# Two expert tiles at a time: pairs in one PSUM bank, and a 48-row remainder filled to 128 rows

## The chip, the cores and the metric

The kernel runs on one core of one Trainium2 chip. The core has five engines with queues of their own: TensorE (PE in the rows), VectorE (DVE), ScalarE (ACT), GpSimd (POOL) and SyncE (SP), and they meet at semaphores. The metric is the device time of one execution in microseconds, and lower is better. Before and after are each a median of several executions.

## The reference

4096 tokens of width 256 (x is 128 x 32 x 256) go through two layers. Each has a stage with adapters and a routed feed-forward stage. What is changed here is the routed stage of layer 0. Every token takes its 2 best of 8 experts, and an expert has 176 hidden columns:

```python
probs = jax.nn.softmax(router_logits.astype(jnp.float32), axis=-1)
topk_w, topk_idx = jax.lax.top_k(probs, K)            # K = 2 of E = 8
topk_w = topk_w / jnp.sum(topk_w, axis=-1, keepdims=True)
...
g = jnp.einsum('bsh,ehi->besi', x, Wg)                # h 256, i 176
u = jnp.einsum('bsh,ehi->besi', x, Wu)
h = jax.nn.silu(g) * u
y = jnp.einsum('besi,eih->besh', h, Wd)
out = jnp.einsum('bse,besh->bsh', combine.astype(x.dtype), y)
```

The layer before it (a dense feed-forward with adapters per sequence) and the layer behind it (a projection and a mixture with low-rank experts) are not touched.

## The kernel before

The program has three phases, and each ends with all engines meeting. Phase 1 computes the dense layer, routes the tokens and makes a list of tiles: the pairs (token, expert) are sorted by expert and cut into tiles of 128 tokens that have one expert each. There are at most NT = 72 tiles, and `turn_experts` and `tile_tokens` say which expert and which tokens each has. Phase 2 (`phase_2`, L843 to L1095) computes the experts tile by tile. It is where the change lies. Phase 3 gathers the results y for each token and computes layer 1.

All products are made in three passes from a high and a low part of each operand (`mm3`, L103 to L108), so every operand is split: ScalarE casts the high part, VectorE subtracts it for the low one. A tile n of phase 2 goes through these steps:

- **gather**, GpSimd, L1083: an indirect transfer of the 128 tokens' rows from h to `xg`, one of 8 rooms (RX). In between GpSimd splits a piece of phase 3's weights (L1067, L1069), one for every two tiles; SyncE loads the pieces.
- **turn_x**, TensorE, L920: two transposes into the bank `px[n % 2]`; **split_x**: ScalarE L981 and VectorE L1015 make `xh` and `xl`.
- **gate_up**, L106 to L108 to `pg[n % 2]`: 6 matmuls of 352 columns (gate and up of 176 side by side).
- **silu**, ScalarE L986, and **hidden**, VectorE L1019: silu(gate) x up to `hid`, which is 256 wide, its columns from 176 on being zero (L1043).
- **turn_hidden**, L934: two transposes to `ph[n % 2]`; **split_hidden**, L991 and L1024: `hh` and `hl`.
- **down**, to `py[n % 2]`: 3 matmuls of 256 columns over the first 128 hidden rows, and 3 over the remaining 48 (`dwh`, `dwl`, an array of 48 rows for all experts, loaded and split at the phase's start, L907, L1003 and L1057).
- **take_y**, VectorE L1030: to `yb`, of which SyncE stores 128 KB (L897).

The eight PSUM banks are used up by two each of px, pg, ph and py, and the SBUF rings have four rooms. Each engine runs its steps in the order that is written for it, and TensorE's order staggers the tiles: gate_up(n), turn_x(n+2), down(n-2), turn_hidden(n-1). TensorE's 72 tiles are written out one by one; the other four engines run `over_turns`: a first turn of 8 tiles, a hardware loop over turns and a last one. The expert of a tile is a register on TensorE, read as a word of eight experts for each turn (`word`, L944) and taken apart for each tile (`of_expert`).

Of the kernel before, what the change touches and what calls it, by code (L numbers as in the profile page):

```python
# [841 lines left out]

def phase_2(nc, A, big, signals):  # L843

    wh, wl, mh, ml, ident = (big[n] for n in ("wh", "wl", "mh", "ml", "ident_f"))
    RX, R4 = UNROLL, 4
    cf_iota = big["cf"][:, 2:2 + E]
    with ExitStack() as memory:
        m = Mem(nc, memory, signals, "p2")
        sp_passed, dve_passed, pool_passed, pe_passed = (  # L850
            big[n] for n in ("sp_passed", "dve_passed", "pool_passed", "pe_passed"))
        tokens = [m.sb(f"tokens{n}", [P, UNROLL // 2], U32) for n in range(2)]
        xg = m.sb("xg", [P, RX, D])
        xh, xl = (big[n][:, :, :].rearrange("p k (n d) -> p (k n) d", d=D) for n in ("xh", "xl"))
        hid = m.sb("hid", [P, R4, 2 * P])
        hh, hl = m.sb("hh", [P, R4, 2 * P], F32R), m.sb("hl", [P, R4, 2 * P], F32R)
        yb = m.sb("yb", [P, R4, D])
        draw = m.sb("draw", [IMR, E * D])
        dwh, dwl = m.sb("dwh", [IMR, E * D], F32R), m.sb("dwl", [IMR, E * D], F32R)
# [4 lines left out]
        px, pg, ph, py = ([m.pb(f"{n}{i}", [P, G]) for i in range(2)] for n in ("px", "pg", "ph", "py"))  # L864

        (x_turned, x_hi, x_lo, gu_done, s_done, hu_done, h_turned, h_hi, h_lo, y_done, y_taken, tokens_copied,
         piece_hi, piece_lo, down_in, down_hi, down_lo, hid_zero, placed) = (m.sem(n) for n in (
             "x_turned x_hi x_lo gu_done s_done hu_done h_turned h_hi h_lo y_done y_taken tokens_copied "
# [3 lines left out]
        y_stored = [m.sem(f"y_stored{n}") for n in range(R4)]  # L872

        def over_turns(eng, body):

            body(0, True, False)
            with eng.Fori(1, TURNS - 1) as i:
                body(i, False, False)
            body(TURNS - 1, False, True)

        def steps(i, first, last):

            for j in range(UNROLL + (2 if last else 0)):
                yield j, i * UNROLL + j

        def runs(j, lag, first, last):

            return not (first and j < lag) and not (last and j - lag >= UNROLL)

        with nc.Block() as block:  # L890
            @block.sync
            def _(sp):
                def body(i, first, last):
                    for j, n in steps(i, first, last):
                        if runs(j, 2, first, last):
                            reach_then(sp, y_taken, n - 1, sp_passed)
                            sp.dma_start(A["y"][bass.ds((n - 2) * P, P), :], yb[:, (j - 2) % R4, :]).then_inc(  # L897
                                y_stored[(j - 2) % R4], 16)
                        if j % 2 == 1 and j < UNROLL and not last:
                            q = i * PIECES + j // 2  # L900
                            reach_then(sp, piece_lo, q + 1, sp_passed)
                            load_piece(q + PIECES, j // 2)

                def load_piece(q, room):
                    sp.dma_start(stage[:, room, :], A["w1"][:, bass.ds(q * P1W, P1W)]).then_inc(piece_in[room], 16)

                sp.dma_start(draw[:, :], A["wd2"]).then_inc(down_in, 16)  # L907
                for q in range(PIECES):
                    load_piece(q, q)
                over_turns(sp, body)  # L910
                for n in range(R4):
                    sp.wait_ge(y_stored[n], 16 * NT // R4)

            @block.tensor
            def _(pe):
                def turn_x(n):

                    pe.wait_ge(x_in[n % RX], 16 * (n // RX + 1))
                    for k in range(KD):
                        last = pe.transpose(px[n % 2][:, k * P:(k + 1) * P], xg[:, n % RX, k * P:(k + 1) * P], ident[:, :])  # L920
                    last.then_inc(x_turned, 1)

                def gate_up(n, weights):
                    pe.wait_ge(x_lo, n + 1)
                    for k in range(KD):
                        last = mm3(pe, pg[n % 2][:, 0:2 * IM],
                                   (xh[:, n % R4, k * P:(k + 1) * P], xl[:, n % R4, k * P:(k + 1) * P]),
                                   weights[k], k == 0, k == KD - 1)
                    last.then_inc(gu_done, 1)

                def turn_hidden(n):
                    pe.wait_ge(hu_done, n + 1)
                    for k in range(2):
                        last = pe.transpose(ph[n % 2][:, k * P:(k + 1) * P], hid[:, n % R4, k * P:(k + 1) * P], ident[:, :])  # L934
                    last.then_inc(h_turned, 1)

                def down(n, weights):
                    pe.wait_ge(h_lo, n + 1)
                    out, s = py[n % 2][:, 0:D], n % R4
                    mm3(pe, out, (hh[:, s, 0:P], hl[:, s, 0:P]), weights[0], True, False)  # L940
# [20 lines left out]
                for n in range(NT + 2):  # L961
                    if n < NT:
                        if n % UNROLL == 0:
                            experts = word(n // UNROLL)
# [1065 lines left out]
```

## Time and profile before

| | us |
|---|---|
| median of 3 runs | 1293.06 (1288.55 to 1293.57) |
| the profiled execution | 1293.51 |
| its span | 1291.6 |
| TensorE busy | 1187.7 (92%) |
| VectorE busy | 705.4 (55%) |
| ScalarE busy | 442.4 (34%) |
| GpSimd busy | 436.7 (34%) |

Phase 2 lies between 511 and 708 us of the span. A timeline gives instructions in order of time: start, duration, engine, line and operation, output and inputs, and in square brackets how long the engine sat idle before it and what ended that. The distance between two starts on TensorE is what a matmul really takes from the engine, since matmuls overlap and their durations contain the pipeline.

### The profile page before, as it was taken

How to read it: one execution, taken by the hardware profiler on the slowest of the kernel's cores; microseconds unless marked ns; L12 is line 12 of the kernel's file. 1: busy time of each engine (PE TensorE's matmuls, PEld its weight loads, DVE VectorE, ACT ScalarE, POOL GpSimd, SP SyncE). 2: the span in 40 equal slices, each digit the busy share in tenths (PEclk: the TensorE clock that was granted, in tenths of full speed). 3: DMA queues.
4: the chain of work that ended last, by engine and by line, in shares of the span. 5: the costliest groups of instructions: out<-in, count | busy, mean ns of one | idle time of the engine just before them, and what ended most of it. 6: DMA issues, size and time to landing. Idle time of an engine off the chain costs nothing. (4 is left out here: it accounts for less than half of the span.)

```text
span 1291.6 us, 18534 instructions
## 1 busy us (share of the span) xinstructions
PE 1187.7 (92%) x5842; PEld 954.5 (74%) x5842; DVE 705.4 (55%) x1533; ACT 442.4 (34%) x871; POOL 436.7 (34%) x454
## 2 busy tenths in 40 slices
PE   6999999999999983999997358999999999999997
PEld 5787878787777862888886236787878787878776
DVE  4336353544536355566664145667676767665652
ACT  4332323222232311433332134535353535352421
POOL 0213222222223120766662314343434343422232
PEclk9999999999999995899998579999999999999998
DMA  5011010000010001344443202121202021200000
GB/s 203 1 46 30 21 30 25 25 25 25 25 46 11 23 5 48 117 131 135 127 130 82 89 22 68 33 66 30 70 29 69 30 67 32 66 25 33 1 33 17
DMA packets 52153, 67.57 MB, mean 52 GB/s; under 512 B 5819, under 2 KB 44497, under 8 KB 52049
## 3 DMA queue, kind: packets, MB, share of 16 engines
q1 hardware_dynamic: 45569, 49.00, 12.0%
q0 software_dynamic: 6528, 17.83, 5.1%
q8 instruction: 34, 0.56, 0.2%
q14 instruction: 22, 0.18, 0.1%
HBM read 44.79 MB, written 22.02 MB: 52 GB/s over the span
## 5 line engine op out<-in xcount | busy, mean ns | idle before, releaser
L825 POOL TENSOR_TENSOR p_hl<-p_s,p_hh 128x512 fp32r<-128x512 f32 x64 | 84.1, 1315 | 350.2 <-ACT p_hh L583 350.2
L674 DVE TENSOR_TENSOR p_s<-p_s,p_pair 128x512 f32<-128x512 f32 x64 | 43.9, 686 | 151.3 <-ACT p_s L578 150.2
L1822 POOL TENSOR_TENSOR p_cl<-p_s,p_ch 128x512 fp32r<-128x512 f32 (+1 forms) x48 | 68.5, 1427 | 169.3 <-ACT p_ch L1536 169.2
L578 ACT ACTIVATE p_s<-p_pair 128x512 f32<-128x512 f32 x64 | 38.3, 598 | 233.8 <-PE p_pair L108 233.8
L1682 DVE TENSOR_TENSOR p_s<-p_s,p_pair 128x512 f32<-128x512 f32 (+1 forms) x96 | 65.2, 684 | 93.8 <-ACT p_s L1531 90.5
L1822 POOL TENSOR_TENSOR p_ml<-p_mx,p_mh 128x512 fp32r<-128x512 f32 (+1 forms) x48 | 66.5, 1388 | 111.6 <-ACT p_mh L1541 111.6
L106 PE MATMUL p_pair<-w_xl,w_wh 128*128 128x512 f32 x256 | 102.2, 399 | 0.0
L107 PE MATMUL p_pair<-w_xh,w_wl 128*128 128x512 f32 x256 | 101.2, 395 | 0.0
L108 PE MATMUL p_pair<-w_xh,w_wh 128*128 128x512 f32 x256 | 101.1, 395 | 0.0
L1531 ACT ACTIVATE p_s<-p_pair 128x512 f32<-128x512 f32 (+1 forms) x96 | 57.2, 596 | 107.1 <-PE p_pair L108 105.8
L1843 POOL DMA_INDIRECT w_xraw<-y,p_places x64 | 65.9, 1030 | 78.2 <-DVE p_xc L1637 64.9
L1689 DVE TENSOR_TENSOR p_s<-p_s,p_wv 128x512 f32<-128x512 f32 x96 | 80.0, 846 | 3.9 <-ACT p_wv L1524 1.5
L106 PE MATMUL p_pair<-p_ul,w_wh 128*128 128x512 f32 x192 | 78.2, 407 | 3.4 <-DVE p_s L1682 3.4
L1083 POOL DMA_INDIRECT p_xg<-h,p_tokens x72 | 71.0, 986 | 27.5 <-POOL p_tokens L1079 12.2
L106 PE MATMUL p_pair<-p_yl,w_wh 128*128 128x512 f32 x176 | 71.8, 408 | 4.0 <-DVE p_s L1682 4.0
L107 PE MATMUL p_pair<-p_uh,w_wl 128*128 128x512 f32 x192 | 75.1, 391 | 0.0
L108 PE MATMUL p_pair<-p_uh,w_wh 128*128 128x512 f32 x192 | 74.8, 390 | 0.0
L107 PE MATMUL p_pair<-p_yh,w_wl 128*128 128x512 f32 x176 | 70.4, 400 | 0.0
L108 PE MATMUL p_pair<-p_yh,w_wh 128*128 128x512 f32 x176 | 70.0, 397 | 0.0
L106 PE MATMUL p_pf<-w_wl,p_mh 128*128 128x256 f32 x192 | 58.1, 303 | 0.0
L108 PEld LDWEIGHTS p_pair<-w_xh,w_wh 128*128 128x128 f32 x256 | 48.1, 188 | 11.6
L107 PEld LDWEIGHTS p_pair<-w_xh,w_wl 128*128 128x128 f32 x256 | 48.2, 188 | 10.5
(321 smaller groups left out, 3242.0 us busy)
## 6 DMA issues: line engine op xcount, KB each, us to landing
y<-p_yb SPq DMA_DIRECT2D x72, 128.0 KB, 1.9
p_stage<-w SPq DMA_DIRECT2D x36, 121.5 KB, 2.5
w_xraw<-xT SPq DMA_DIRECT2D x8, 512.0 KB, 3.8
h<-p_rows SPq DMA_DIRECT2D x8, 512.0 KB, 3.2
p_xc<-x SPq DMA_DIRECT2D x8, 512.0 KB, 4.5
x<-p_xc SPq DMA_DIRECT2D x8, 512.0 KB, 3.0
p_yo<-x SPq DMA_DIRECT2D x8, 512.0 KB, 3.9
out<-p_yo SPq DMA_DIRECT2D x8, 512.0 KB, 3.0
```

What stands on the lines that cost most here:

```text
L106: pe.matmul(out, wh, xl, start=start, stop=False, skip_group_check=True)
L107: pe.matmul(out, wl, xh, start=False, stop=False, skip_group_check=True)
L108: return pe.matmul(out, wh, xh, start=False, stop=stop, skip_group_check=True)
L578: nc.scalar.activation(s[:, c % 2, :], pair[c % 2][0][:, :], ACT.Silu).then_inc(s_done, 1)
L674: nc.vector.tensor_tensor(s[:, c % 2, :], s[:, c % 2, :], pair[c % 2][1][:, :], ALU.mult).then_inc(h_done, 1)
L825: nc.gpsimd.tensor_tensor(hl[:, c % RING, :], s[:, c % 2, :], hh[:, c % RING, :], ALU.subtract).then_inc(h_lo, 1)
L1083: nc.gpsimd.indirect_dma_start(xg[:, j, :], None, A["h"], bass.IndirectOffsetOnAxis(ap=tokens[half][:, place:place + 1], axis=0)).then_inc ...
L1531: nc.scalar.activation(s[r(c), c % 2, i, :], up_gate(c)[0], ACT.Silu).then_inc((s0_done, s1_done)[i], 1)
L1682: V.tensor_tensor(sv, sv, up_gate(c)[1], ALU.mult).then_inc((m0_done, m1_done)[i], 1)
L1689: V.tensor_tensor(sv, sv, wv[r(c), q, i, :], ALU.mult).then_inc((c0_done, c1_done)[i], 1)
L1822: nc.gpsimd.tensor_tensor(out, a, b, ALU.subtract).then_inc(sem, 1)
L1843: nc.gpsimd.indirect_dma_start(yg[:, b, k, :], None, A["y"], bass.IndirectOffsetOnAxis(ap=places[:, at:at + 1], axis=0)).then_inc(y_in[b], 16)
```

## The change

Phase 2 works on pairs of tiles, 36 of them (NP). A step is made for both tiles of a pair before the next step begins, and on ScalarE and VectorE one instruction does both: 512 columns for x, the hidden tile and y, 2 x 176 for silu and product. `px`, `ph` and `py` are one bank each that holds both tiles, `pg` is two banks, one for each tile; there is no second set. SBUF rings have two rooms of a pair (RX is 4 pairs). On TensorE the order is now gate_up(p), down(p-2), turn_hidden(p-1), turn_x(p+2). gate_up also waits for hu_done of the pair before, and turn_x for x_lo of the pair before. In down the first 128 rows of both tiles come first, then the remainder of both. The remainder of Wd is filled with zeros on the host from 48 to 128 rows, and its load, cast and subtraction are on 128 partitions. No engine has a loop any more; the copies of token numbers (L1079) are gone, GpSimd issues the gathers straight from `tile_tokens`, and 6 pairs ahead of its first piece. SyncE stores a pair at once (256 KB).

```diff
-    RX, R4 = UNROLL, 4
+    RX, R2 = 4, 2
+    AHEAD = RX + 2
...
-        draw = m.sb("draw", [IMR, E * D])
-        dwh, dwl = m.sb("dwh", [IMR, E * D], F32R), m.sb("dwl", [IMR, E * D], F32R)
+        draw = m.sb("draw", [P, E * D])
+        dwh, dwl = m.sb("dwh", [P, E * D], F32R), m.sb("dwl", [P, E * D], F32R)
...
-        px, pg, ph, py = ([m.pb(f"{n}{i}", [P, G]) for i in range(2)] for n in ("px", "pg", "ph", "py"))
+        pg = m.pb("pg", [P, 2, G])
+        px, ph, py = (m.pb(n, [P, 2, D]) for n in ("px", "ph", "py"))
...
+                for p in range(NP):
+                    store(p)
+                    if p + PIECES < NP:
+                        sp.wait_ge(piece_lo, p + 1)
+                        load_piece(p + PIECES)
...
+                def turn_x(p):
+
+                    pe.wait_ge(x_in[p % RX], 32 * (p // RX + 1))
+                    reach(pe, x_lo, p)
+                    for n in range(2):
+                        for k in range(KD):
+                            last = pe.transpose(px[:, n, k * P:(k + 1) * P], xg[:, p % RX, n, k * P:(k + 1) * P], ident[:, :])
...
+                def gate_up(p, weights):
+                    pe.wait_ge(x_lo, p + 1)
+                    reach(pe, hu_done, p)
+                    for n in range(2):
+                        for k in range(KD):
+                            last = mm3(pe, pg[:, n, 0:2 * IM],
...
+                def down(p, weights):
+                    pe.wait_ge(h_lo, p + 1)
                     for k in range(2):
...
-                    mm3(pe, out, (hh[:, s, 0:P], hl[:, s, 0:P]), weights[0], True, False)
-                    mm3(pe, out, (hh[0:IMR, s, P:2 * P], hl[0:IMR, s, P:2 * P]), weights[1], False, True).then_inc(y_done, 1)
+                        for n in range(2):
+                            last = mm3(pe, py[:, n, :], tuple(a[:, p % R2, n, k * P:(k + 1) * P] for a in (hh, hl)),
+                                       weights[n][k], k == 0 and n == 0, k == 1)
+                    last.then_inc(y_done, 1)
...
+                        gate_up(p, [c[0] for c in chosen[p]])
+                    if p >= 2:
+                        if p == 2:
                             pe.wait_ge(down_lo, 1)
-                        down(n - 2, chosen[n - 2][1])
-                    if 1 <= n <= NT:
-                        turn_hidden(n - 1)
+                        down(p - 2, [c[1] for c in chosen[p - 2]])
+                    if 1 <= p <= NP:
+                        if p == NP:
+                            pe.wait_ge(hu_done, NP)
+                        turn_hidden(p - 1)
+                    if p + 2 < NP:
+                        turn_x(p + 2)
...
+                for p in range(NP + 2):
+                    if p < NP:
+                        hidden(p)
+                    if p >= 2:
+                        take_y(p - 2)
+                    if 1 <= p <= NP:
+                        split_hidden(p - 1)
+                    if p + 2 < NP:
+                        split_x(p + 2)
...
+                def gather(p):
+                    reach(pool, x_turned, p - RX + 1)
+                    for n in range(2):
+                        tile = 2 * p + n
+                        nc.gpsimd.indirect_dma_start(xg[:, p % RX, n, :], None, A["h"], bass.IndirectOffsetOnAxis(
+                            ap=big["tile_tokens"][:, tile:tile + 1], axis=0)).then_inc(x_in[p % RX], 16)
+
+                for p in range(NP + AHEAD):
+                    if p < NP:
+                        gather(p)
+                    if p >= AHEAD:
+                        split_piece(p - AHEAD)
```

TensorE in the middle of phase 2 before, from the x transposes of one tile to the gate and up of the next. A row is line, instruction, output and inputs, shape of the output, and the semaphores waited for; `m_mh`, `m_ml` are the weights of the experts, `p_dwh`, `p_dwl` the remainder of the down weights.

```order
L920 MATMUL p_px<-w_ident_f,p_xg 128x128 [waits p2_x_in0]
L920 MATMUL p_px<-w_ident_f,p_xg 128x128
L106 MATMUL p_py<-m_ml,p_hh 128x256 [waits p2_h_lo]
L107 MATMUL p_py<-m_mh,p_hl 128x256
L108 MATMUL p_py<-m_mh,p_hh 128x256
L106 MATMUL p_py<-p_dwl,p_hh 128x256
L107 MATMUL p_py<-p_dwh,p_hl 128x256
L108 MATMUL p_py<-p_dwh,p_hh 128x256
L934 MATMUL p_ph<-w_ident_f,p_hid 128x128 [waits p2_hu_done]
L934 MATMUL p_ph<-w_ident_f,p_hid 128x128
L954 ISA x3
L106 MATMUL p_pg<-m_ml,w_xh 128x352 [waits p2_x_lo]
```

The same place after the change, from the middle of a down to the next gate and up:

```order
L106 MATMUL p_py<-m_ml,p_hh 128x256
L107 MATMUL p_py<-m_mh,p_hl 128x256
L108 MATMUL p_py<-m_mh,p_hh 128x256
L106 MATMUL p_py<-p_dwl,p_hh 128x256
L107 MATMUL p_py<-p_dwh,p_hl 128x256
L108 MATMUL p_py<-p_dwh,p_hh 128x256
L106 MATMUL p_py<-p_dwl,p_hh 128x256
L107 MATMUL p_py<-p_dwh,p_hl 128x256
L108 MATMUL p_py<-p_dwh,p_hh 128x256
L924 MATMUL p_ph<-w_ident_f,p_hid 128x128 x4
L907 MATMUL p_px<-w_ident_f,p_xg 128x128 [waits p2_x_lo,p2_x_in0]
L907 MATMUL p_px<-w_ident_f,p_xg 128x128 x3
```

The x transposes stood between gate_up and down and now stand behind the hidden ones, eight in a row; behind them come six register instructions and a gate_up that waits for p2_hu_done and p2_x_lo.

VectorE in the middle of the first turn before (`p_hid` is the hidden tile, `w_xl` the low part of x, `p_yb` the taken y, `p_hl` the low part of the hidden tile):

```order
L1019 TENSOR_TENSOR p_hid<-p_hid,p_pg 128x176 [waits p2_s_done]
L1015 TENSOR_TENSOR w_xl<-p_px,w_xh 128x256 [waits p2_x_hi]
L1030 COPY p_yb<-p_py 128x256 [waits p2_y_done]
L1024 TENSOR_TENSOR p_hl<-p_ph,p_hh 128x256 [waits p2_h_hi]
L1019 TENSOR_TENSOR p_hid<-p_hid,p_pg 128x176 [waits p2_s_done]
```

VectorE after the change:

```order
L1010 TENSOR_TENSOR p_hid<-p_hid,p_pg 128x2x176 [waits p2_s_done]
L1019 COPY p_yb<-p_py 128x512 [waits p2_y_stored0,p2_y_done]
L1014 TENSOR_TENSOR p_hl<-p_ph,p_hh 128x512 [waits p2_h_hi]
L1005 TENSOR_TENSOR w_xl<-p_px,w_xh 128x512 [waits p2_x_hi]
L1010 TENSOR_TENSOR p_hid<-p_hid,p_pg 128x2x176 [waits p2_s_done]
```

The split of x went from the second to the last place of a round, and each row is for two tiles.

## Rows read from the trace of the kernel before

**Rows 1.** Busy time by stretch: PE, PEld, DVE, ACT, POOL, then PEclk, DMA

```profile
550.00:600.00 50.00, 50.00 (x325) 44.05 (x326) 31.43 (x83) 19.25 (x61) 31.25 (x46) 1.00 0.45 134
```

**Rows 2.** Timeline of TensorE, one tile in phase 2

```profile
560.48 0.41 PE L106 MATMUL p_pg<-m_ml,w_xh 128*128 x1
560.72 0.32 PE L107 MATMUL p_pg<-m_mh,w_xl 128*128 x1
...
561.52 0.38 PE L920 MATMUL p_px<-w_ident_f,p_xg 128*128 128x128 f32 x2
561.66 0.37 PE L106 MATMUL p_py<-m_ml,p_hh 128*128 x1
561.87 0.28 PE L107 MATMUL p_py<-m_mh,p_hl 128*128 x1
561.98 0.28 PE L108 MATMUL p_py<-m_mh,p_hh 128*128 x1
562.19 0.38 PE L106 MATMUL p_py<-p_dwl,p_hh 48*128 x1
...
562.73 0.44 PE L934 MATMUL p_ph<-w_ident_f,p_hid 128*128 128x128 f32 x2
562.93 0.41 PE L106 MATMUL p_pg<-m_ml,w_xh 128*128 x1
```

**Rows 3.** Timeline of TensorE in phase 3, eight transposes in a row

```profile
1176.13 1.03 PE L1261 MATMUL p_pf<-w_ident_f,p_xc 128*128 128x128 f32 x8
1176.92 0.48 PE L106 MATMUL p_pair<-p_yl,w_wh 128*128 128x512 f32 x1
```

**Rows 4.** The page's costliest groups: busy us, mean ns | idle before, releaser

```profile
L674 DVE TENSOR_TENSOR p_s<-p_s,p_pair 128x512 f32<-128x512 f32 x64 | 43.9, 686 | 151.3 <-ACT p_s L578 150.2
...
L1531 ACT ACTIVATE p_s<-p_pair 128x512 f32<-128x512 f32 (+1 forms) x96 | 57.2, 596 | 107.1 <-PE p_pair L108 105.8
```

**Rows 5.** Timeline of the phase's tail

```profile
697.25 0.32 PE L108 MATMUL p_pg<-m_mh,w_xh 128*128 x1
...
697.61 0.32 ACT L986 ACTIVATE p_hid<-p_pg 128x176 f32<-128x176 f32 x1 [0.60 <-PE p_pg L108]
...
698.62 0.44 PE L934 MATMUL p_ph<-w_ident_f,p_hid 128*128 128x128 f32 x2
...
699.09 0.37 ACT L991 CAST p_hh<-p_ph 128x256 fp32r<-128x256 f32 x1 [1.16 <-PE p_ph L934]
699.50 0.42 DVE L1024 TENSOR_TENSOR p_hl<-p_ph,p_hh 128x256 fp32r<-128x256 f32 x1 [0.35 <-ACT p_hh L991]
...
699.98 0.38 PE L106 MATMUL p_py<-m_ml,p_hh 128*128 x1 [0.92 <-DVE p_hl L1024]
...
704.98 0.42 DVE L1030 COPY p_yb<-p_py 128x256 f32<-128x256 f32 x1 [2.04 <-PE p_py L108]
707.62 0.40 SPq L1216 DMA_DIRECT2D p_xc<-x  x1
```

**Rows 6.** Timeline of GpSimd in phase 2, a piece and a gather

```profile
569.10 0.39 POOL L1067 CAST w_wh<-p_stage 128x243 f32 x1 [0.20 <-DMA p_stage<-w]
569.65 0.70 POOL L1069 TENSOR_TENSOR w_wl<-p_stage,w_wh 128x243 f32 x1 [0.16 <-POOL w_wh L1067]
...
571.79 0.95 POOL L1083 DMA_INDIRECT p_xg<-h,p_tokens  x1 [0.30 <-issue]
```

**Rows 7.** Busy time by stretch, the phase's start

```profile
513.00:515.00 2.00, 0.00 (x0) 0.00 (x0) 0.91 (x2) 0.00 (x0) 1.18 (x2) 0.50 1.01 184
```

**Rows 8.** Timeline of the phase's start

```profile
515.87 1.90 ACT L1003 CAST p_dwh<-p_draw 48x2048 fp32r<-48x2048 f32 x1 [7.57 <-DMA p_draw<-wd]
...
533.29 0.41 PE L106 MATMUL p_pg<-m_ml,w_xh 128*128 x1
```

**Rows 9.** Groups by line of phase 2, the table of silu

```profile
L986 ACT ACT_TABLE_LOAD x1 | 1.3, 1283 | 3.4 <-PE p_pg L108 3.4
```

**Rows 10.** Busy time by stretch, the phase's tail

```profile
700.00:706.00 6.00, 4.02 (x14) 2.74 (x14) 1.27 (x3) 0.37 (x1) 0.00 (x0) 0.55 0.12 44
```

More of the change, by code:

```diff
@@ L871, in phase_2 @@
         x_in = [m.sem(f"x_in{n}") for n in range(RX)]
[L872 to L888, printed above, removed]
+        y_stored = [m.sem(f"y_stored{n}") for n in range(R2)]
+        y_v = A["y"].rearrange("(n p) d -> p n d", p=P)
         with nc.Block() as block:
@@ L892, in _ @@
             def _(sp):
[L893 to L902, printed above, removed]
@@ L914, in _ @@
+                for n in range(R2):
+                    sp.wait_ge(y_stored[n], 16 * NP // R2)
             @block.tensor
             def _(pe):
[L916 to L920, printed above, removed]
-                    last.then_inc(x_turned, 1)
[L923 to L928, printed above, removed]
-                    last.then_inc(gu_done, 1)
@@ L1003, in _ @@
                 nc.scalar.copy(dwh[:, :], draw[:, :]).then_inc(down_hi, 1)
-                split_x(0, 0)
-                split_x(1, 1)
+                split_x(0)
+                split_x(1)
                 act.wait_ge(hid_zero, 1)
-                over_turns(act, body)
+                for p in range(NP + 1):
+                    if p < NP:
+                        silu(p)
+                    if p >= 1:
+                        split_hidden(p - 1)
+                    if p + 2 < NP:
+                        split_x(p + 2)
@@ L1011, in _ @@
                 V = nc.vector
-                def split_x(n, j):
-                    dve.wait_ge(x_hi, n + 1)
-                    V.tensor_tensor(xl[:, j % R4, :], px[j % 2][:, 0:D], xh[:, j % R4, :], ALU.subtract).then_inc(x_lo, 1)
-                def hidden(n, j):
-                    dve.wait_ge(s_done, n + 1)
-                    V.tensor_tensor(hid[:, j % R4, 0:IM], hid[:, j % R4, 0:IM], pg[j % 2][:, IM:2 * IM],
-                                    ALU.mult).then_inc(hu_done, 1)
-                def split_hidden(n, j):
-                    dve.wait_ge(h_hi, n + 1)
-                    V.tensor_tensor(hl[:, j % R4, :], ph[j % 2][:, 0:2 * P], hh[:, j % R4, :], ALU.subtract).then_inc(h_lo, 1)
@@ L1043, in _, with split_x, hidden @@
-                V.memset(hid[:, :, IM:2 * P], 0.0).then_inc(hid_zero, 1)
+                def split_x(p):
+                    dve.wait_ge(x_hi, p + 1)
+                    V.tensor_tensor(xl[:, p % R2, :, :], px[:, :, :], xh[:, p % R2, :, :], ALU.subtract).then_inc(x_lo, 1)
+                def hidden(p):
+                    dve.wait_ge(s_done, p + 1)
+                    h = hid[:, p % R2, :, 0:IM]
+                    V.tensor_tensor(h, h, pg[:, :, IM:2 * IM], ALU.mult).then_inc(hu_done, 1)
@@ new lines, in split_hidden, with take_y @@
+                def split_hidden(p):
+                    dve.wait_ge(h_hi, p + 1)
+                    V.tensor_tensor(hl[:, p % R2, :, :], ph[:, :, :], hh[:, p % R2, :, :], ALU.subtract).then_inc(h_lo, 1)
+                def take_y(p):
+                    dve.wait_ge(y_done, p + 1)
+                    reach(dve, y_stored[p % R2], 16 * (p // R2))
+                    V.tensor_copy(yb[:, p % R2, :, :], py[:, :, :]).then_inc(y_taken, 1)
+                V.memset(hid[:, :, :, IM:2 * P], 0.0).then_inc(hid_zero, 1)
```

147 lines of the change are left out of this document (52 added, 95 removed).

## The prediction

> **What bounds the kernel now.** I read the busy time by stretch first. In the middle of the expert phase TensorE is busy for 50.00 of 50.00 us at full granted clock, while VectorE has 31.43, ScalarE 19.25 and GpSimd 31.25 us [rows 1]. The window holds 325 matmuls, and a tile has 16 (6 for gate and up, 2 transposes of x, 6 for down, 2 transposes of the hidden tile). That is 20.3 tiles in 50 us, or 2.46 us a tile and 4.92 us for two. So in this phase a saving on TensorE counts in full, as long as nobody else becomes late. A busy TensorE is not yet a full one, since the ends of matmuls are modelled; the distance from one start to the next tells more.
>
> The starts of one tile are the second view [rows 2]. Gate and up: the first matmul takes 0.24 us (560.48 to 560.72), the next five together 0.80 (to 561.52), so 0.16 each. The pair of x transposes takes 0.14 (to 561.66). Down: 0.21 for the first, then 0.11. From there to the first matmul of 48 rows it is 0.21 (561.98 to 562.19) where 0.11 to 0.12 would do, and the three of 48 rows take 0.54 (to 562.73) where three would take 0.35. The pair of hidden transposes takes 0.20 (to 562.93). Thus three things in a tile are no work: the passage into the 48-row matmuls and out of them (0.10 + 0.19 = 0.29 us), and a late second matmul after each of the two pairs of transposes (0.08 before gate and up, 0.10 before down).
>
> **The change, part by part.** The work on TensorE is the same: 72 tiles, 16 matmuls each, the same columns.
>
> (1) The remainder is filled to 128 rows. The 0.29 us should go, twice for a pair: 0.58 us. The number of columns stays, so the matmuls themselves cost nothing more. The bound on the other side is 0: the gap could belong to the change of operand tile and not to the rows. As both tiles of a pair now change from the 128-row part to the remainder together, one of the two gaps (0.29) would go even then. I take 0.58, because 561.87 to 561.98 is 0.11 under a change of operands too (m_mh with p_hl, then p_hh) and only the change of rows shows 0.2.
>
> (2) Transposes together. Eight in a row take 0.79 us from the first to the matmul behind them (1176.13 to 1176.92) [rows 3], as much as the four pairs of now with their ends. The late second matmul now comes once a pair, behind turn_x and before gate_up; before down stands a matmul now. That saves 0.08 + 0.10 x 2 = 0.28 us a pair, or 0.08 if down shows it for its own reason (it also waits there).
>
> The sum for a pair: gate and up 0.24 + 11 x 0.162 = 2.02; down 12 x 0.116 = 1.39; eight transposes 0.79; 0.02 for the read of the experts' word every fourth pair. T = 4.22 us against 4.92. With neither of the uncertain savings it is 4.22 + 0.29 + 0.10 = 4.6.
>
> The Trainium skill speaks against part (1): "TensorE: Matmul & The Clock Gate", under "Why this matters for your kernels", has it that a matmul with 32 contracted rows takes the same time as one with 128. By that sentence alone filling gives 0 and T would be 4.5. The trace agrees for the matmul alone and not for its neighbours, where the starts stand 0.2 apart. The section "Key Properties" of "TensorEngine Tiling (Array Packing)" says that a change of the tiling mode drains the engine; by that rule the whole 0.58 goes. I hold with the second, as the gap stands at the change of rows.
>
> (3) Single banks. gate_up(p) now waits for hu_done of pair p-1, and behind it on TensorE everything is queued. Between the end of gate_up(p-1) and gate_up(p) TensorE has down, four and four transposes: 1.39 + 0.79 = 2.18 us. The others need: ScalarE starts its silu 0.36 us after the start of the last matmul (697.25 to 697.61) [rows 5], which is 0.20 after its slot; silu of 352 columns costs at most the 0.60 of one of 512; the product at most 0.69 [rows 4]; two hand-overs of 0.04 and 0.07. That is 1.6 us at most, and 0.58 us are left. ScalarE has split_x of the pair before in front of it, and VectorE as well; both end over 1 us before gate_up does. Cost 0, and if the cover were gone, what exceeds 2.18 would be paid in each pair.
>
> (4) down(p-2) waits for h_lo of its pair. From the start of the transposes in the tail: 0.47 to ScalarE (698.62 to 699.09), VectorE, and 0.48 from VectorE's start to the next matmul [rows 5]. For a pair: 0.47 + 0.20 (two transposes more) + 0.60 + 0.04 + 0.69 + 0.07 = 2.07 us. TensorE now has four transposes, four more and gate_up in that time, 2.8 us. 0.7 us are left. VectorE takes y before it (ready 0.1 us after the down's end, 0.69 long, done well before h_hi). Its whole load is at most 4 x 0.69 = 2.8 us of 4.22, ScalarE's 1.8. turn_x(p+2) waits for x_lo(p+1), about 1.9 us before it is wanted: 0.
>
> (5) GpSimd. Its loop of waits goes, two gathers and one piece for each pair stay. The cast is 0.39, 0.16 to the second half, 0.70 for it, a gather 0.95 with 0.30 before it, twice [rows 6]: 3.75 us. It fits into 4.22 with 0.5 to spare. Gathers run ahead by four pairs, the pieces now by six. SyncE's wait for piece_lo(p+1) stands behind the store of pair p and before that of p+1; by then the piece is a whole pair old.
>
> (6) The start. The remainder's load grows from 0.4 to 1.0 MB. The queues moved 184 GB/s in 513 to 515 us with a share of 1.01 [rows 7], at which 0.65 MB more are 3.6 us; a faster rate behind it makes it less, so 3 (bounds 1 and 5). ScalarE's cast of it (1.90 us at 515.87 [rows 8]) then ends at 520.8, VectorE's subtraction at about 523.1 (I take it 0.4 longer than the cast), its split_x(0) at 523.8, and only then may turn_x(1) go, as px is one bank. gate_up(0) starts at 525.0. The clock is at its lower level (0.50 in rows 7, 1.2 GHz, at which 352 columns take 0.29): 12 x 0.29 and a little, 3.6 us. Then the wait of part (3) with the load of the silu table, 1.3 us [rows 9]: gate_up(1) at 531.4. It takes 3.6, eight transposes 2.0: gate_up(2) at 537.0, ended at 539.0. Before, tile 5 had its gate and up from 533.29 [rows 8] and so to 534.35. Lag: 4.7 us (bounds 3 and 7).
>
> (7) The tail. Before, from the last gate and up (end 697.41) to the first transfer of the next phase at 707.62 it is 10.2 us [rows 5]. After: down(33) 1.4; the chain of part (4) from there, 2.07; down(34) 1.5; the chain again, 2.07; down(35) at the lower clock (0.55 in 700 to 706 [rows 10]) 2.6; take_y 0.3 + 0.69; store 2.2 and 0.4 for its double size. 13.2 us, 3.0 more (bounds 1.5 and 4.5).
>
> **The sum.** From pair 2 on, 33 pairs: 33 x (4.92 - 4.22) = 23.1, and 0.4 for the last of them, which has no turn_x in it. 23.5 - 4.7 - 3.0 = 15.8 us. The words of the experts and their stalls of 0.07 us every eighth tile are in the 2.46. The profiled execution took 1293.51 us at a span of 1291.6, against a median of 1293.06: 1293.5 - 15.8 = **1277.7 us**.
>
> **The rivals.**
> Switch stays. The gap is one of operands and of waits, not of rows: T 4.6, 33 x 0.38 = 12.5 us less saved, 1290. With only the 0.29 it is 1287. For it: the first matmul of down shows 0.21 whatever stood ahead. Against it: the 0.54 for three. 12 in 100.
> Another engine paces. GpSimd's 3.7 or one of the chains of (3) and (4) comes to 4.5: 33 x 0.28 = 9 us, 1287. It decides from 0.5 us more on GpSimd, 0.6 on the silu chain. Against it: the durations stem from rows. 12 in 100.
> The ends cost double. Start and tail 15 instead of 7.7: 1285. The start stands on a chain of six guesses. 8 in 100.
> Slower: the clock. A short wait in each pair, from the one bank of gate and up, takes the clock down: it fell to 0.55 in 700 to 706, where TensorE waited for VectorE between downs. Each pair at the lower level costs 4.2 us more, so from four pairs the gain is gone and from six it is slower; with ten it is 1320. Against it: part (3) leaves 0.58 us, and rows 1 has 1.00 throughout. 6 in 100.
> "TensorE: Matmul & The Clock Gate", Part 4 (PE-mode transpose), of the Trainium skill says that transposes don't count as busy for the clock. By that rule the block of eight would feed this rival. The trace speaks against it: eight stand together at 1176.13 and the matmuls behind keep their distance.
>
> **How the numbers follow.** The forecast has 62 in 100, with 1270 (T 4.15, ends 5 us) to 1284. To hold 8 in 10 the range takes in the two rivals at 1285 and 1287: 1270 to 1289. Half a per cent, 6.5 us, is what a measurement of this kernel can tell: below 1286.6 is faster. The forecast, the ends and half of the next two: 0.83; same 0.10; slower 0.07.
>
> **What would show it.** In the profile after: 16 matmuls a tile at 2.11 us, so some 23.7 tiles in 50 us; starts of 0.12 throughout down; no idle time of TensorE before gate and up, nor before down; GpSimd waiting for turn_x and not the other way round; gate_up(0) near 525; the phase's end near 692. Starts of 0.2 inside down would bring the first rival. TensorE waiting for p_hid or p_hl in each pair means that a chain was longer than I added up. A clock under 1.00 in the middle means the last.

## The result, and the profile after

The changed kernel takes 1272.32 us (median of four runs, 1271.91 to 1272.97), the kernel before 1291.52 (four runs, 1288.55 to 1293.57). The ratio is 0.985, with an interval of 0.983 to 0.988. So the change brings 19.2 us where 15.8 were forecast; the 1277.7 us on record are 5.4 too many. The profiled execution took 1272.14 us at a span of 1270.3.

Busy time by stretch, after, with the columns of [rows 1]: the middle of the expert phase, its start twice, its tail.

```profile
550.00:600.00 50.00, 50.00 (x381) 50.00 (x381) 29.97 (x48) 18.27 (x36) 35.77 (x48) 1.00 0.52 154
513.00:515.00 2.00, 0.00 (x0) 0.00 (x0) 1.17 (x3) 0.00 (x0) 1.46 (x2) 0.50 0.80 332
515.00:517.00 2.00, 0.00 (x0) 0.00 (x0) 0.00 (x0) 0.71 (x1) 1.63 (x2) 0.50 0.99 365
680.00:690.00 10.00, 3.19 (x26) 2.74 (x24) 2.33 (x6) 0.59 (x1) 1.24 (x3) 0.84 0.22 70
```

TensorE is as full as in [rows 1] and its clock as high, but 381 matmuls fit into the 50 us where 325 did. At 32 for a pair that is 4.20 us a pair; by the starts it is 4.22 or 4.23. One pair in the timeline of all engines, after (start, duration, engine, line, operation, and in brackets the idle time ahead and who ended it):

```profile
600.51 0.47 ACT L979 ACTIVATE p_hid<-p_pg 128x352 f32<-128x352 f32 x1 [1.30 <-PE p_pg L108]
...
600.90 0.28 PE L108 MATMUL p_py<-m_mh,p_hh 128*128 x1
...
601.01 0.52 DVE L1010 TENSOR_TENSOR p_hid<-p_hid,p_pg 128x352 f32<-128x352 f32 x1 [0.96 <-ACT p_hid L979]
601.02 0.28 PE L106 MATMUL p_py<-p_dwl,p_hh 128*128 x1
...
601.73 0.60 PE L924 MATMUL p_ph<-w_ident_f,p_hid 128*128 128x128 f32 x4
...
602.52 0.41 PE L106 MATMUL p_pg<-m_ml,w_xh 128*128 x1
...
603.04 0.98 POOL L1061 DMA_INDIRECT p_xg<-h,w_tile_tokens  x1 [0.81 <-PE p_px L907]
```

The passage from m_mh to p_dwl is now 0.12 (600.90 to 601.02), and so is every other start inside down. In [rows 2] it was 0.21 into the 48 rows. The product of the hidden pair ends at 601.53 and the gate and up that waits for it starts at 602.52, so 0.99 us are to spare (0.92 without the hand-over of 0.07 that the prediction counts). GpSimd waits 0.81 us for TensorE, not the other way round. The eight transposes take 0.79 (601.73 to 602.52), as in [rows 3].

The two ends of the phase. First the start, after, in the timeline:

```profile
511.53 0.33 SPq L888 DMA_DIRECT2D p_draw<-wd  x1
...
516.29 1.90 ACT L987 CAST p_dwh<-p_draw 128x2048 fp32r<-128x2048 f32 x1 [7.70 <-DMA p_draw<-wd]
...
518.22 2.29 DVE L1035 TENSOR_TENSOR p_dwl<-p_draw,p_dwh 128x2048 fp32r<-128x2048 f32 x1 [3.99 <-ACT p_dwh L987]
...
519.20 1.11 PE L907 MATMUL p_px<-w_ident_f,p_xg 128*128 128x128 f32 x4 [9.26 <-DMA p_xg<-h,w_tile_tokens]
...
521.81 1.09 PE L907 MATMUL p_px<-w_ident_f,p_xg 128*128 128x128 f32 x4 [1.49 <-DVE w_xl L1005]
...
523.66 0.66 PE L106 MATMUL p_pg<-m_ml,w_xh 128*128 x1 [0.76 <-issue]
...
527.62 1.28 ACT L979 ACT_TABLE_LOAD   x1 [4.10 <-PE p_pg L108]
...
530.08 0.63 PE L106 MATMUL p_pg<-m_ml,w_xh 128*128 x1 [1.69 <-DVE p_hid L1010]
...
534.90 0.40 PE L106 MATMUL p_pg<-m_ml,w_xh 128*128 x1 [0.33 <-DVE p_hid L1010]
```

And the tail, after:

```profile
675.80 0.32 PE L108 MATMUL p_pg<-m_mh,w_xh 128*128 x1
...
679.38 0.38 PE L106 MATMUL p_py<-m_ml,p_hh 128*128 x1 [1.40 <-DVE p_hl L1014]
...
682.90 0.38 PE L106 MATMUL p_py<-m_ml,p_hh 128*128 x1 [1.40 <-DVE p_hl L1014]
...
684.62 0.69 DVE L1019 COPY p_yb<-p_py 128x512 f32<-128x512 f32 x1 [1.78 <-PE p_py L108]
687.95 0.37 SPq L1194 DMA_DIRECT2D p_xc<-x  x1
```

Below I measure the expert phase in each kernel from the issue of the remainder's load (511.53 here) to the first transfer of the next phase (687.95): 176.4 us after. Before, the load's issue is this row, and the end is in [rows 5], so it was 196.4.

```profile
511.23 0.34 SPq L907 DMA_DIRECT2D p_draw<-wd  x1
```

The phase gives 20.0 of the 21.3 us by which the two spans differ. The rest is code that the change doesn't touch. The code behind the phase is the same in every kernel of this document and took between 582.4 and 586.2 us in their traces, so a difference of a few microseconds is read from the phase and not from the median.

### The profile page after: what moved, and what is told of

The parts are those of the page before. It is cut to its first block and busy times, and to the rows that moved or that the text cites. A ratio compares the mean times of both kernels' runs of the same rounds, so it can differ in the third digit from the quotient of the medians.

```text
span 1270.3 us, 17264 instructions
## 1 busy us (share of the span) xinstructions
PE 1160.3 (91%) x5842; PEld 949.4 (75%) x5842; DVE 683.9 (54%) x1389; ACT 428.2 (34%) x763; POOL 434.4 (34%) x436
## 5 line engine op out<-in xcount | busy, mean ns | idle before, releaser
L1061 POOL DMA_INDIRECT p_xg<-h,w_tile_tokens x72 | 71.0, 986 | 74.6 <-POOLq L375 36.4
L106 PEld LDWEIGHTS p_pair<-w_xl,w_wh 128*128 128x128 f32 x256 | 48.2, 188 | 10.5
```

The lines of the kernel that those rows point to most:

```text
L106: pe.matmul(out, wh, xl, start=start, stop=False, skip_group_check=True)
L1061: nc.gpsimd.indirect_dma_start(xg[:, p % RX, n, :], None, A["h"], bass.IndirectOffsetOnAxis(ap=big["tile_tokens"][:, tile:tile + 1], axis= ...
```

## The experiments

The kernel before was run beside each group: its medians were 1291.03 (group a, and where nothing else is said), 1293.14 (a5 and the b kernels), 1291.51 (c and d) and 1291.53 us (e). The b kernels were executed once each, so of them the rows count, not the last microsecond.

**a1: the change with 48 rows again in down.**

```diff
-  last = mm3(pe, py[:, n, :], tuple(a[:, p % R2, n, k * P:(k + 1) * P] for a in (hh, hl)),
+  rows = P if k == 0 else IMR
+  last = mm3(pe, py[:, n, :], tuple(a[0:rows, p % R2, n, k * P:(k + 1) * P] for a in (hh, hl)),
...
-  tuple(a[:, bass.ds(rest, D)] for a in (dwh, dwl))]
+  tuple(a[0:IMR, bass.ds(rest, D)] for a in (dwh, dwl))]
```

> The changed kernel with the remainder's matmuls over 48 rows again (load and split stay at 128 rows). Theory (the passage into and out of the 48-row matmuls costs 0.29 us, once a pair here): a pair takes 4.22 + 0.29 = 4.51 us, 36 x 0.29 = 10.4 us more than the changed kernel, 1283 us. Rival (the gaps came from the waits and the mix of transposes): a pair stays at 4.22 and the time at 1272.

Measured: 1285.85 us (1284.48 to 1289.52), ratio 0.996 (0.994 to 0.998). TensorE, a1:

```profile
563.32 0.28 PE L108 MATMUL p_py<-m_mh,p_hh 128*128 x1
563.53 0.38 PE L106 MATMUL p_py<-p_dwl,p_hh 48*128 x1
563.75 0.28 PE L107 MATMUL p_py<-p_dwh,p_hl 48*128 x1
563.87 0.28 PE L108 MATMUL p_py<-p_dwh,p_hh 48*128 x1
...
564.23 0.28 PE L108 MATMUL p_py<-p_dwh,p_hh 48*128 x1
564.43 0.66 PE L924 MATMUL p_ph<-w_ident_f,p_hid 128*128 128x128 f32 x4
564.93 0.60 PE L907 MATMUL p_px<-w_ident_f,p_xg 128*128 128x128 f32 x4
```

The only edit is the number of rows. It costs at four places: into the 48 rows 0.21 instead of 0.12, from the first of them to the second 0.22 instead of 0.12, out of them 0.20 instead of 0.12, and the four transposes behind take 0.50 instead of 0.44. Together that is 0.34 us, and the pair takes 4.56 (560.72 to 565.28 from gate and up to gate and up) instead of 4.22. The rival that the gap belongs to the change of operands falls. The Trainium skill's sentence that 32 contracted rows take the time of 128 ("TensorE: Matmul & The Clock Gate", "Why this matters for your kernels") agrees with the 48-row matmuls among themselves, 0.12 apart. It says nothing of their neighbours, where the time lies.

**a2: the kernel before with the filled remainder alone,** tiles one by one, two banks of each kind. The host fills the array with zeros as in the change.

```diff
-  draw = m.sb("draw", [IMR, E * D])
+  draw = m.sb("draw", [P, E * D])
...
-  (hh[0:IMR, s, P:2 * P], hl[0:IMR, s, P:2 * P])
+  (hh[:, s, P:2 * P], hl[:, s, P:2 * P])
```

> The kernel before with nothing but the remainder filled to 128 rows. Theory (0.29 us a tile goes): 72 x 0.29 = 20.9 us less than before, less about 0.5 us for the bigger load, 1271 us, as good as the whole change. TensorE would then do a tile in 2.18 us, which is also what the chain from the hidden transposes to down needs (1.37 us + 0.80 for down). Rival A (that chain or GpSimd paces tile by tile): a tile comes to 2.3 to 2.45 us and the time to 1277 to 1290. Rival B (the gap isn't of rows): 1291.

Measured: 1268.60 us (1268.00 to 1271.11), ratio 0.983 (0.981 to 0.985). That is below the whole change. The phase takes 172.9 us, 3.5 less than with the whole change. TensorE, a2, a tile, and the place where the words of eight tiles are read:

```profile
561.37 0.38 PE L920 MATMUL p_px<-w_ident_f,p_xg 128*128 128x128 f32 x2
561.50 0.36 PE L106 MATMUL p_py<-m_ml,p_hh 128*128 x1
561.71 0.28 PE L107 MATMUL p_py<-m_mh,p_hl 128*128 x1
561.82 0.28 PE L108 MATMUL p_py<-m_mh,p_hh 128*128 x1
561.94 0.28 PE L106 MATMUL p_py<-p_dwl,p_hh 128*128 x1
...
572.95 0.38 PE L934 MATMUL p_ph<-w_ident_f,p_hid 128*128 128x128 f32 x2
573.25 0.42 PE L106 MATMUL p_pg<-m_ml,w_xh 128*128 x1
```

Most tiles take 2.11 to 2.13 us where they took 2.45 to 2.47: the change of rows cost 0.34 here too. At the word's read the step from the hidden transposes to gate and up is 0.30 instead of 0.14, so eight tiles take 17.25 us (556.00 to 573.25) and two take 4.31. The tile-wise order is thus 0.09 us a pair behind the pairs, some 3 us in the phase, and wins more than that back at the ends. Its first gate and up stands at 520.25 although the megabyte is loaded at the same place, and from its last gate and up (675.70) to the next phase (683.71) it takes 8.0 us, where the pairs take 12.0.

**a3: the change with turn_x between gate_up and down,** so that only four transposes stand together.

```diff
                         turn_hidden(p - 1)
-                    if p + 2 < NP:
-                        turn_x(p + 2)
...
                         gate_up(p, [c[0] for c in chosen[p]])
+                    if p + 2 < NP:
+                        turn_x(p + 2)
```

> The changed kernel with turn_x(p+2) between gate_up and down, as before, so the eight transposes stand four and four. Theory (a late second matmul behind each block of transposes, 0.08 to 0.10 us): a pair takes 4.22 + 0.10 = 4.32 us, 36 x 0.10 = 3.6 us more, 1276 us. Rival (nothing is gained by putting them together): 1272.

Measured: 1284.13 us (1283.11 to 1285.24), ratio 0.995 (0.992 to 0.997), the pair 4.58. That is 12 us over the change, far beyond what the transposes' place could cost. The timeline of a3:

```profile
599.90 0.68 DVE L1005 TENSOR_TENSOR w_xl<-p_px,w_xh 128x512 fp32r<-128x512 f32 x1
...
600.25 0.32 PE L108 MATMUL p_pg<-m_mh,w_xh 128*128 x1
...
600.73 0.63 PE L907 MATMUL p_px<-w_ident_f,p_xg 128*128 128x128 f32 x4 [0.15 <-DVE w_xl L1005]
```

The step into turn_x is 0.48 us instead of 0.16, and VectorE's subtraction that reads the one bank of px ends at 600.58. With one bank turn_x can't stand there: the bank comes free just after it is wanted. So this run tests the bank, not the transposes, and I repeated it without that wait as a5.

**a4: the change with two banks each for px, ph and py,** gate and up still in one allocation of two banks.

```diff
-  px, ph, py = (m.pb(n, [P, 2, D]) for n in ("px", "ph", "py"))
+  px, ph, py = ([m.pb(f"{n}{i}", [P, 2, D]) for i in range(2)] for n in ("px", "ph", "py"))
...
-  reach(pe, x_lo, p)
+  reach(pe, x_lo, p - 1)
```

> The changed kernel with two banks each for px, ph and py (all eight banks are used then; pg stays at one set). Theory (in the middle of the phase one bank costs nothing, only at the start turn_x(1) waits for split_x(0), 1.5 us): a pair stays at 4.22 us, the time falls by 0 to 1.5 us, 1271. Rival (single banks hold the pairs up): a pair gets shorter than 4.22 and the time falls by more than 3 us.

Measured: 1271.38 us (1268.55 to 1273.03), ratio 0.985 (0.983 to 0.987). By the time it is no different from the change. The pair is the same 4.22, so the single banks cost nothing in the middle. The phase, though, takes 172.9 us in the profiled execution (1268.55 us), 3.5 less, and all of it comes at the start. a5, with the same banks, has 173.4. TensorE, a4, the first matmul of the first two gate and up, with the load's issue at 510.58:

```profile
520.60 0.66 PE L106 MATMUL p_pg<-m_ml,w_xh 128*128 x1 [0.60 <-DVE w_xl L1005]
...
527.02 0.40 PE L106 MATMUL p_pg<-m_ml,w_xh 128*128 x1 [1.69 <-DVE p_hid L1010]
527.26 0.33 PE L107 MATMUL p_pg<-m_mh,w_xl 128*128 x1
```

Counted from the load's issue the first is 2.1 us earlier than in the change (10.02 instead of 12.13), above all since turn_x(1) no longer waits 1.49 for px. And the second runs at full clock (0.24, then 0.16 from start to start) where the change has the lower level, which is 1.45 us less (527.02 to 529.03 against 530.08 to 533.54). This second part can't be put down to the banks. a1 has the single banks and the start of the change, with nearly the same waits of TensorE (1.49, 0.75 and 1.76 us, against 1.49, 0.76 and 1.69), and its second gate and up runs at full clock all the same, 529.93 to 531.95:

```profile
529.93 0.40 PE L106 MATMUL p_pg<-m_ml,w_xh 128*128 x1 [1.76 <-DVE p_hid L1011]
530.17 0.33 PE L107 MATMUL p_pg<-m_mh,w_xl 128*128 x1
```

So the second banks are worth 2.1 us at the start, and the other 1.45 us came or stayed away from one execution to the next. The code behind the phase varies by more than either, so that the medians don't show them.

**a5: a4 with turn_x between gate_up and down.**

> turn_x between gate_up and down once more, now with two banks each for px, ph and py. In a3 TensorE waited at turn_x for VectorE's split of x of the pair before, 4.58 us a pair. Theory 1 (that wait came from the one bank of px; apart from it, parting the transposes costs one more late matmul): a pair takes 4.22 + 0.10 = 4.32 us, 1275 us. Theory 2 (the place of turn_x itself costs what a3 showed): 4.58 us and 1284.

Measured: 1272.66 us (1270.17 to 1273.91), ratio 0.984 (0.983 to 0.986); the phase 173.4. TensorE, a5:

```profile
600.25 0.60 PE L907 MATMUL p_px<-w_ident_f,p_xg 128*128 128x128 f32 x4
600.60 0.37 PE L106 MATMUL p_py<-m_ml,p_hh 128*128 x1
600.81 0.28 PE L107 MATMUL p_py<-m_mh,p_hl 128*128 x1
...
602.12 0.60 PE L924 MATMUL p_ph<-w_ident_f,p_hid 128*128 128x128 f32 x4
602.47 0.41 PE L106 MATMUL p_pg<-m_ml,w_xh 128*128 x1
```

The late second matmul before down is back (0.21, so 0.09 more). But a block of four transposes takes 0.35 alone, twice 0.71, where the eight take 0.79: the seam between the blocks costs what the seam to down did. The pair is 4.24 (598.23 to 602.47), 0.02 more than in the change. Standing together or apart is the same.

**b1, b2, b4: a longer way from gate and up to the product.** One, two or four idle copies on ScalarE ahead of each silu.

```diff
                     reach(act, h_turned, p - 1)
+                    for n in range(4):
+                        reach(act, idled, 4 * p + n)
+                        nc.scalar.copy(idle[:, :], draw[:, 0:2 * D]).then_inc(idled, 1)
```

> The changed kernel with one idle copy of 512 columns (about 0.6 us, nobody reads it) on ScalarE ahead of each silu. In the profile after, the product of silu and up ends 0.92 us before the gate_up that waits for it can use it. Theory (that is real slack): a pair stays at 4.22 us. Rival (one bank of gate and up is already close to the path): longer.

> Two idle copies ahead of each silu, one waiting for the other, about 1.4 us. Theory: what exceeds the slack of 0.92 us is paid, 0.5 us a pair, 4.7 us, 1289 us, and TensorE waits for p_hid in each pair. The clock: if short waits in each pair take it down, as the fourth rival of the prediction had it, the pair is far longer, some 8 us; if they do not, the granted clock stays at 1.00.

> Four idle copies ahead of each silu, about 2.8 us. Theory: 2.8 - 0.92 = 1.9 us of wait in each pair, 6.1 us a pair, 1340 us, at a full clock. Rival (a TensorE that idles a third of the time loses its clock): over 8 us a pair, 1410 us and more, with a granted clock well under 1.00.

Measured: b1 1276.47 us, pair 4.22 or 4.23, the phase 177.3; b2 1286.14 us, pair 4.54 to 4.56; b4 1337.73 us, pair 5.84. Four copies take 2.57 us in b4's trace, so one 0.64. The slack takes the first whole. Two copies are 1.28 us and cost 0.32 to 0.34 a pair, four are 2.57 and cost 1.62, so either way 0.95 us are covered. That is the 0.99 of the profile less a hand-over (0.92 by the prediction's count), and not 0.58. What b1 has over the change lies, but for 0.9 us, outside the phase. The diff above is b4's. For b4, the busy time by stretch, and what TensorE waited for in 560 to 650 us (in total, times, longest):

```profile
550.00:600.00 50.00, 37.59 (x271) 35.72 (x271) 19.71 (x35) 33.36 (x62) 25.63 (x34) 1.00 0.39 107
```

```profile
PE p_pg L106 <- DVE p_hid L1014: 20.7, 15, 1.4
```

TensorE idles a quarter of the time, up to 1.4 us at once in every pair, and the granted clock stays at 1.00, the level of 2.4 GHz. For waits of that length in the middle of the phase, the rival that short waits bring the clock down falls. "TensorE: Matmul & The Clock Gate", Part 4, of the Trainium skill keeps transposes out of what counts as busy; even with eight of them beside each wait the clock did not move here.

Longer waits are another matter. At the start of b1 the clock has come up by 526.64, then TensorE waits 2.75 us, for the idle copy and the silu table, and the matmuls of the second gate and up start 0.29 apart again until 533.40 (granted clock 0.89 in 527 to 531 us, 0.69 in 531 to 535):

```profile
530.34 0.63 PE L106 MATMUL p_pg<-m_ml,w_xh 128*128 x1 [2.75 <-DVE p_hid L1014]
```

**c1, c2, d1: the start.** c1 is the change with the remainder's load held back until the first two pairs are gathered, and its cast and subtraction put behind the first silu and its followers; c2 adds to that the silu table asked for ahead of the phase and the two banks of a4; d1 is a2 with the early table, the load held back until the first two tiles are gathered, and the cast and subtraction behind the first two splits.

```diff
+                for p in range(2):
+                    sp.wait_ge(x_in[p], 32)
                 sp.dma_start(draw[:, :], A["wd2"]).then_inc(down_in, 16)
...
-                act.wait_ge(down_in, 16)
-                nc.scalar.copy(dwh[:, :], draw[:, :]).then_inc(down_hi, 1)
                 split_x(0)
...
+                    if p == 0:
+                        act.wait_ge(down_in, 16)
+                        nc.scalar.copy(dwh[:, :], draw[:, :]).then_inc(down_hi, 1)
```

> The changed kernel with the remainder's load held back until the first two pairs of x have landed, and its cast and subtraction moved behind the first silu. In the profile after, the first transposes waited for the gathers until 519.2 and VectorE's subtraction stood before split_x(0). Theory (the start is set by the load and what hangs on it): gate_up(0) starts 2 to 2.5 us earlier than 523.7, the time falls by 2 us to 1270. Rival (the clock's rise sets the start, and the early work is done at the lower clock anyway): under 1 us.

> c1 with the table of silu loaded ahead of the first split and with two banks for px, ph and py. Expected beside c1: 1.3 us from the table, up to 1 us from the bank of px at the start, 1267.5 us; if the clock's rise sets the start, no better than c1.

> The kernel before, tile by tile, with the remainder filled (a2) and the table of silu loaded early, the remainder's load behind the first two gathers and its cast behind the first two splits. a2 took 1268.6. Theory: 1 to 2 us less, 1267, so that filling alone beats the pairs; a pair's worth of 4.32 us here against 4.22 costs 36 x 0.10 = 3.6 us, and the shorter start and tail give it back.

Measured: c1 1272.10 us (1269.15 to 1272.49), ratio 0.984 (0.982 to 0.986); c2 1269.36 (1267.00 to 1270.16), 0.982 (0.980 to 0.984); d1 1272.26 (1271.42 to 1272.61), 0.985 (0.983 to 0.987). These kernels issue the load later, so I count their phases from VectorE's write of the tile list, which in the others stands 0.73 or 0.74 us ahead of the issue (510.79 in the change, 509.76 in c1). In c1 the first gate and up comes at 520.13, by that count 2.5 us earlier than in the change, as the theory had it, and the next phase at 685.19, 1.7 us earlier (174.7 us for the phase), but the median doesn't move: the code behind the phase took 2.8 us longer in c1's trace. In c1 TensorE's clock comes up only within the third gate and up (granted 0.50 in 527 to 531 us, 0.81 in 531 to 535), where in the change it did at the end of the second. All runs of c2 lie below the lowest of the change. Its phase takes 172.7 us, which a4 has within 0.2, so the trace shows nothing that the held-back load and the early table add to the second banks. d1 went against what I expected: 3.7 us slower than a2, with a phase of 177.1 us against 172.9. Its timeline:

```profile
523.17 2.29 DVE L1065 TENSOR_TENSOR p_dwl<-p_draw,p_dwh 128x2048 fp32r<-128x2048 f32 x1 [5.86 <-ACT p_dwh L1011]
...
525.76 0.69 PE L939 MATMUL p_ph<-w_ident_f,p_hid 128*128 128x128 f32 x2 [2.81 <-DVE p_hid L1025]
```

ScalarE, in order, waits for the load and casts it (to 523.14) before the first silu. The subtraction of the large remainder, moved off the wait for the gathers, now stands before the first product (523.17 to 525.46), and TensorE waits 2.81 us for that. The clock comes up by 530.04 where a2 has it at 525.81. The time ahead of the first gathers was idle on ScalarE and VectorE; that is the free place for it, and the kernel had it there.

**e1: a2 with the silu table asked for ahead of the phase,** nothing else.

```diff
+                nc.scalar.activation(early[:, :], cf_iota, ACT.Silu)
                 act.wait_ge(down_in, 16)
                 nc.scalar.copy(dwh[:, :], draw[:, :]).then_inc(down_hi, 1)
```

> The kernel before with the filled remainder alone, and the silu table asked for ahead of the expert phase. In the fill-only run the load of the table (1.28 us at 522.46) lay beside work of TensorE, whose starts there show no gap, so taking it away is worth at most 0.3 us: 1268.3 if the 1268.6 of the fill-only run was no lucky sample. The theory that filling carries the whole gain and the pairs return less than they cost expects a median of 1267 to 1270, below the 1272.3 of the whole change, a pair of tiles in 4.31 us, some 371 matmuls in 550 to 600 us, and 173 us from the start of the phase to the next phase's first load. The rival, that the fill-only run only looked better by the spread of the other phases, expects 1270.5 to 1274 with the same pair.

Measured: 1268.68 us (1266.82 to 1269.68, five runs), ratio 0.982 (0.981 to 0.984). The phase takes 172.9 us again (511.54 to 684.44): the early table is worth nothing there, and a2 was no lucky sample. All five runs of e1 and all four of a2 lie below the lowest of the change (1271.91). Filling alone is the faster kernel, by 3.6 us as medians go (1272.32 less 1268.68, with the kernel before at 1291.52 and 1291.53 beside them). The phases differ by 3.5 us, of which the late clock of the change's profiled execution may be 1.45.

## Why the prediction was right, and where it wasn't

**The fill** (step 1). Right in kind, and too small: 0.58 us for two tiles, where a1 shows 0.34 for the one switch of a pair and a2 0.68 for the two of before. I had found 0.29 a switch in [rows 2] and missed the transposes behind the 48 rows, which take 0.06 longer: 0.20 for the pair of hidden transposes in [rows 2], 0.14 in a2. The rule of "TensorEngine Tiling (Array Packing)", "Key Properties", in the Trainium skill, that a change of tiling mode drains the engine, would fit a cost at the change. No run here shows that 48 rows are another tiling mode; the 0.34 us are this case's.

**Transposes together** (step 2). Wrong as a saving: 0.28 us a pair were forecast, and grouping gives 0.02, by the count that follows and by a5 against the change (four and four against eight). I had read the eight of [rows 3] as being as cheap as four pairs. In a2 a pair takes 0.14, so four take 0.55, and eight take 0.79. That is 0.24 more. What goes in return are three of the four late second matmuls of two tiles, two at 0.09 before down and one at 0.08 before gate and up, 0.26. So the time only changed its place. T was right all the same at 4.22, because I had added it up from durations with the 0.79 in it, and not as 4.92 less the two savings, which would have been 4.06 (its parts came out at 2.01, 1.42 and 0.79, for 2.02, 1.39, 0.79 and 0.02). That the two sums didn't agree was the sign that one of the savings was not there. What the pairs do save in the middle is 0.09 us against a2 (4.31 to 4.22): those 0.02, and 0.04 by the reads of the experts' words, which a2's order shows as 0.30 instead of 0.14 every eighth tile and the pairs hide. The last 0.03 I can't assign; one tile of the eight takes 2.19.

**Single bank of gate and up** (step 3). Right, cost 0. The slack is 0.92 us by the same count, not 0.58, above all since silu takes 0.47 and the product 0.52, less than the bounds I took from rows of 512 columns. b1 and b2 stand on either side of it. The rival of an engine that paces falls with it, but a3 shows how near it was: with turn_x one place earlier the bank of px costs 0.34 us a pair (4.58 against 4.24 in a5). The order of the change is what its single banks allow.

**h_lo, and GpSimd** (steps 4 and 5). Right. In the middle of the phase TensorE waits for neither, and GpSimd waits for TensorE.

**The start** (step 6). Too dear: 4.7 us forecast. gate_up(0) came at 523.66 (forecast 525.0), gate_up(1) at 530.08 (531.4), gate_up(2) from 534.90 to 536.91 (537.0 to 539.0). By my own measure (the end of gate_up(2) against 534.35 before) the lag is 2.6, and 2.3 without the later begin of the phase. The step that failed is the first, 3 us more for the load: ScalarE's cast stands at 516.29, 0.42 later than in [rows 8] at a phase that begins 0.30 later. The queues moved 332 to 365 GB/s where I had worked from 184.

With it the path failed. I had split_x(0) wait for the load, its cast and its subtraction, but the subtraction ends at 520.51 and ScalarE's cast of x only at 520.95. That cast stands behind the transposes, and these waited for the gathers until 519.20. Before, they started at 517.29:

```profile
517.29 0.69 PE L920 MATMUL p_px<-w_ident_f,p_xg 128*128 128x128 f32 x2 [7.64 <-DMA p_xg<-h,p_tokens]
```

Counted from the start of the first gather (512.33, before 512.08) it is 6.87 us against 5.21, for the gathers of a pair instead of a tile and beside the larger load. In c1, where the remainder and the pieces are issued behind these gathers, it is 4.35. So my sum had no term for the gathers, and they make 1.7 of the 2.9 us by which the first gate and up lags by the same count; the wait of turn_x(1) for the single bank, 1.49 us, is most of the rest.

The clock was low for gate_up(1), which takes 3.46 us, as forecast, and came up in its last two matmuls. So the eight transposes behind it took 1.36 us with a wait of 0.33 in it, where I had 2.0. But gate_up(1) takes 2.02 in a1 with the same start and nearly the same waits. So this order of work doesn't by itself keep the lower level through gate_up(1). That it did so here was bad luck, as far as these traces show, and 1.45 us of the lag hang on it.

**The tail** (step 7). 13.2 us forecast, 12.0 measured (675.96 to 687.95), so 1.8 more than before and not 3.0. The two chains measured 2.00 (677.38 to 679.38, and 680.90 to 682.90), as forecast at 2.07. What failed is the lower clock for the last down: from 682.90 to VectorE's copy it takes 1.72, where I had 2.6 and 0.3. TensorE had waited 1.40 us ahead of each of the last two downs, longer than the 0.92 of before, and its starts stayed 0.12 apart.

**The sum.** In the middle 33 pairs gave about 23.6 us (before, a pair came to 4.94 with the reads of the words, after to 4.225), against 23.1. Start and tail took 2.3 and 1.8 instead of 4.7 and 3.0, together 3.6 less. With 0.4 for the last pair, as in the prediction, that makes 19.9 and is the phase's 20.0. Of the 5.4 us of error 3.6 are thus in the ends and 0.5 in the middle, and 1.3 lie in phases without an edit. The sum started from the profiled 1293.5 us, 2.0 above the median of the four runs of before. The mechanism and T stood.

**What the pairing was worth.** The question that the sum didn't ask was what the fill alone would do. It carries 22.9 us of a median (1291.53 to 1268.68 in e1), more than the whole change. The pairs return 0.09 us each and pay for it with a coarser start and tail: the first gate and up is 2.7 us later than in a2 from the load's issue (12.13 against 9.40), and the tail is 4.0 longer.

## What to carry to other kernels

A few rows that differ between neighbouring matmuls are worth padding with zeros when TensorE bounds: look in the timeline at the starts on either side of the short ones, not at their duration. Coarser steps are to be costed at both ends of the phase, since they lengthen each chain there, and a change with several parts is worth building with its main part alone. When a sum of durations and a sum of savings disagree, one of the savings isn't there.

## What the runs showed of the hardware

- Going from 128 contracted rows to 48 and back cost 0.34 us (a1), in four pieces, one of them in the transposes behind.
- Four transposes in a row take 0.35 us and eight of two kinds 0.79; the first matmul behind transposes is followed late, by 0.08 to 0.09.
- The clock's rise at the start of the phase varies where the work does not: from the first transposes to the first gate-and-up matmul at full clock it is 13.95 us in the change (519.20 to 533.15) and 10.87 in a1 (519.06 to 529.93), with the same instructions up to there and nearly the same waits. In a4 it is 9.00, in c1 16.85, although TensorE waits less there than in the change. What sets it stays open.
- The load of 1.0 MB over 128 rows had ScalarE's cast start 4.76 us after its issue (511.53 to 516.29). The 0.4 MB over 48 rows took 4.64 (511.23 to 515.87, [rows 8]). I can't say from these runs what makes the smaller one as slow; the same bytes over other numbers of rows weren't tried.
- With TensorE idle for a quarter of each pair, in waits up to 1.4 us, the granted clock stayed at 1.00 (b4). After a wait of 2.75 us at the start of b1 the matmuls ran at the lower level again.
- The gathers land later beside large loads: the first transposes stand 6.87 us behind the start of the first gather in the change and 4.35 in c1, where the remainder and the pieces are issued after the gathers.
